# Reordering two ScalarE steps and two VectorE steps in an eight-core linear layer followed by an int8 layer

## The chip, the cores and the metric

The kernel runs on the 8 NeuronCores of one Trainium2 chip. Every core runs the same program on its own batch element of 512 rows, and no core waits for another. The metric is the device time in microseconds of the slowest core; less is better.

## The reference

Each batch element `x` (512 x 2048, float32) goes through a linear layer with a low-rank addition, and then through a linear layer whose two operands are quantised to int8:

```python
result = jnp.einsum('bsd,od->bso', x, weight)
low = jnp.einsum('bsd,bdr->bsr', x, lora_A[labeler_index])
y = result + jnp.einsum('bsr,or->bso', low, lora_B_w) * 0.5

amax = jnp.clip(jnp.max(jnp.abs(v), axis=-1, keepdims=True), 1e-8, None)   # v: weight2 and y, row by row
scale = amax / 127
q = jnp.clip(jnp.round(v / scale), -128, 127)

out = x + (y_q @ w2_q.T) * y_scale * w2_scale.T
```

`weight` and the second weight are 2048 x 2048, and the rank of the addition is 32.

## The kernel before, in words

Five engines run lists of instructions written out by hand, each in its order, and meet only at semaphores. TensorE is PE in the rows, VectorE is DVE, ScalarE is ACT, GpSimd is POOL, SyncE is SP, which issues most DMAs from one queue in order.

**First layer.** The output is made in 16 blocks of 128 columns (`k`), 512 rows wide, each in one PSUM bank. To keep float32 accuracy each operand is split into a high half and a low half (the rest), and three products are summed. Blocks 0 to 2 ("early") are multiplied in float32r straight from the loaded data. From block 3 on, operands are two float16 halves, for which they are first scaled by powers of two: `x` by `factor` (`x_scale(n)`, eight pieces, VectorE; then `x_high(n)` on ScalarE and `x_low(n)` on VectorE), and each block of `w` by its own `w_factor`. A block's factor takes these steps: ScalarE's `w_sum(k)` takes absolute values and sums (L425), GpSimd's `w_over_partitions(k)` reduces over partitions (L358), VectorE's `w_scales(k)` makes the factor (L607 to L612). Then ScalarE's `w_high(k)` (L430) and VectorE's `w_low(k)` (L616) write the halves, and `b_high`, `b_low` do the same for the block's part of the low-rank factor. `load_w(k + 2)` goes out when block k's `w_low` and `b_low` are done.

**Low-rank stack.** `lora_down` on TensorE makes the low-rank product in float32r while the early blocks run; ScalarE copies it to `low_parts`; TensorE spreads it over four groups of rows (`spread_low`, L907, between the matmuls of block 2); ScalarE copies the result to `low_stack` (L484), and VectorE's `stack_low` (L629) turns two groups into low halves. `lora_up` adds the product with the stack to every block; those of blocks 0 and 1 stand between the matmuls of block 2 (`early_up`).

**Taking y.** When a block is done, ScalarE takes it from its bank: `take_y(u)` writes absolute values to one of two PSUM buffers and copies y. For the three early blocks, VectorE has already written y (`take_early`), and `take_y(0)` to `take_y(2)` only write absolute values (L438). VectorE's `y_largest(u)` (L648 for u = 0, L651 after) keeps a running maximum. As there are two buffers, `take_y(u)` waits for `y_largest(u - 2)`. From block 13 on a block is done in two halves of 256 rows, first all first halves, then the second halves; such a half is a unit `u`.

**Second weight, meanwhile.** Its 16 blocks are quantised within the same loops: VectorE's `w2_largest(j)` (L656), GpSimd's reduction (L363), VectorE's `w2_scales(j)` (L662 to L668), ScalarE's `round_w2(j)` (L447). A turn of VectorE's loop for k is: `w_low(k)`, `b_low(k)`, the waiting `y_largest`, `w2_largest(k - 5)`, `w_scales(k + 1)`, `w2_scales(k - 5)`. After the loop VectorE makes the scales of y and quantises y, and TensorE runs 16 units of the second layer (L937).

Of the kernel before, what the change touches and what calls it, by code (L numbers as in the profile page):

```python
# [48 lines left out]
def build_program(nc, T, D, R, L):  # L49
# [24 lines left out]
    TOGETHER, EARLY = 2, 3  # L74
# [24 lines left out]
    with ExitStack() as ctx:  # L99
# [13 lines left out]
        def sem(name):  # L113
            return ctx.enter_context(nc.semaphore(name))
# [83 lines left out]
        early_used = sem("early_used")  # L198
# [40 lines left out]
        def piece(n):  # L239
            return slice(n * CP, (n + 1) * CP)  # L240
# [5 lines left out]
        def w_block(k):  # L246
            return w_third[:, :] if k == TOGETHER else w_raw[:, raw_slot(k), 0:ROW]
# [4 lines left out]
        def wait_w_loaded(engine, k):  # L252
            engine.wait_ge(w_loaded[raw_slot(k)], DMA * ((k - EARLY) // RAW_SLOTS + 1))
# [7 lines left out]
        def scratch(k):  # L261

            if k < EARLY + 2:
                return w_halves[k - EARLY][:, 1, :, :]
            return w2_ints[:, NQ - 1, :, BANK - P:BANK]
# [127 lines left out]
        def _(act):  # L393
# [10 lines left out]
            def x_high(n):  # L404
                act.wait_ge(x_scaled, n + 1)
                copy(x_halves[:, 0, piece(n), :], x_raw[:, piece(n), :], ACT.Copy).then_inc(x_high_ready, 1)
# [10 lines left out]
            def b_high(k):  # L417
                if k >= B_SLOTS:
                    act.wait_ge(y_done, k - B_SLOTS + 1)
                scale = {} if k < EARLY else {"scale": w_factor[:, k:k + 1]}  # L420
                copy(b_stack[:, k % B_SLOTS, :], b_rows(k), ACT.Copy, **scale).then_inc(b_high_ready, 1)

            def w_sum(k):
                wait_w_loaded(act, k)
                copy(scratch(k), w_block(k).rearrange("p (c n) -> p c n", c=C), ACT.Abs, accum_out=w_top[:, k:k + 1]  # L425
                     ).then_inc(w_top_ready, 1)

            def w_high(k):
                act.wait_ge(w_factor_ready, k - EARLY + 1)
                copy(half(k, 0), w_block(k), ACT.Copy, scale=w_factor[:, k:k + 1]).then_inc(w_high_ready, 1)  # L430

            def take_y(u):
                k, first, n = units[u]
                if u >= 2:
                    act.wait_ge(y_tops_ready, u - 1)
                if u < EARLY:
                    act.wait_ge(y_early_taken, u + 1)
                    copy(abs_ps[u % 2][:, 0:n], y[:, k, first:first + n], ACT.Abs).then_inc(y_abs_ready, 1)  # L438
                else:
                    act.wait_ge(y_done, u + 1)  # L440
                    copy(abs_ps[u % 2][:, 0:n], unit_bank(u), ACT.Abs, scale=w_unscale[:, k:k + 1]).then_inc(y_abs_ready, 1)  # L441
                    copy(y[:, k, first:first + n], unit_bank(u), ACT.Copy, scale=w_unscale[:, k:k + 1]).then_inc(y_taken, 1)

            def round_w2(j):
                q, m = divmod(j, PER_Q)
                act.wait_ge(w2_scaled, j + 1)
                copy(w2_ints[:, q, :, m * P:(m + 1) * P].rearrange("p (c l) n -> p c l n", l=2),  # L447
                     w2_bytes[:, :, :, :].rearrange("p c n l -> p c l n"), ACT.Copy).then_inc(w2_rounded, 1)
# [29 lines left out]
            copy(low_parts[:, :], low_ps[:, :], ACT.Copy, scale=LORA_SCALING / 2).then_inc(low_copied, 1)  # L478
            x_high(1)
            x_high(2)  # L480
            act.wait_ge(early_used, TOGETHER)
            w_sum(3)
            act.wait_ge(low_spread, 1)
            copy(low_stack[:, :], spread_ps[:, :], ACT.Copy).then_inc(low_high_ready, 1)  # L484
            x_high(3)
            x_high(4)
            x_high(5)
            w_high(3)
# [7 lines left out]
            w_sum(5)  # L496
            w_high(5)
            b_high(5)
            w_sum(6)
            taken = 0  # L500
            while taken < done_with[LAG - SLOTS]:
                take_y(taken)
                taken += 1
            for k in range(LAG + 1, NB):
                while taken < done_with[k - SLOTS]:
                    take_y(taken)
                    taken += 1
                w_high(k)
                b_high(k)
                if k + 1 < NB:  # L510
                    w_sum(k + 1)

                if LAG < k < NB - 1:
                    round_w2(k - LAG - 1)
# [25 lines left out]
        def _(dve):  # L540
# [20 lines left out]
            def b_low(k):  # L561
                under, s = slice(P // 2, P), k % B_SLOTS
                b_under = b_stack[under, s, :]
                dve.wait_ge(b_high_ready, k + 1)
                if k < EARLY:
                    v.tensor_tensor(b_under, b_rows(k)[under, :], b_under.bitcast(F32), ALU.subtract).then_inc(b_ready, 1)
                else:
                    v.scalar_tensor_tensor(out=b_under, in0=b_rows(k)[under, :], scalar=w_factor[under, k:k + 1],  # L568
                                           in1=b_under.bitcast(F32), op0=ALU.mult, op1=ALU.subtract).then_inc(b_ready, 1)
# [21 lines left out]
            def x_scale(n):  # L591
                v.tensor_tensor(x_raw[:, piece(n), :], x_raw[:, piece(n), :],  # L592
                                factor[:, :].unsqueeze(1).to_broadcast([P, CP, T]), ALU.mult).then_inc(x_scaled, 1)
# [10 lines left out]
            def w_scales(k):  # L604
                at = slice(k, k + 1)
                dve.wait_ge(w_all_ready, k - EARLY + 1)
                step(v.tensor_scalar(w_power[:, at].bitcast(I32), w_all[:, at].bitcast(I32), EXPONENT_BITS, None,  # L607
                                     ALU.bitwise_and))
                step.settle()
                step(v.tensor_scalar(w_unscale[:, at], w_power[:, at], W_FLOOR, 1.0 / TOP, ALU.max, ALU.mult))  # L610
                step.settle()
                v.reciprocal(w_factor[:, at], w_unscale[:, at]).then_inc(w_factor_ready, 1)  # L612
# [12 lines left out]
            def stack_low():  # L625
                dve.wait_ge(low_high_ready, 1)
                for a in (1, 3):
                    rows = slice(a * QUAD, (a + 1) * QUAD)
                    last = v.tensor_tensor(low_stack[rows, :], spread_ps[rows, :], low_stack[rows, :].bitcast(F32), ALU.subtract)  # L629
                last.then_inc(low_stack_ready, 1)  # L630
# [12 lines left out]
            def y_largest(u):  # L643
                _, first, n = units[u]
                cols = slice(first, first + n)
                dve.wait_ge(y_abs_ready, u + 1)
                if u == 0:
                    v.tensor_copy(y_tops[:, cols], abs_ps[0][:, 0:n]).then_inc(y_tops_ready, 1)  # L648
                else:
                    dve.wait_ge(y_tops_ready, u)  # L650
                    v.tensor_tensor(y_tops[:, cols], abs_ps[u % 2][:, 0:n], y_tops[:, cols], ALU.max).then_inc(y_tops_ready, 1)  # L651
# [73 lines left out]
            x_scale(2)  # L725
            early_w_low(2)
            x_scale(3)
            stack_low()
            x_scale(4)
            x_scale(5)  # L730
            w_scales(3)
            b_low(2)
            x_scale(6)
# [263 lines left out]
```

## Time and profile before

| | us |
|---|---|
| median of 3 runs | 269.6 (269.38 to 270.18) |
| the profiled execution's own time | 270.88 |
| its span on the slowest core (core 6) | 268.8 |
| spans of cores 0 to 7 | 264.4, 265.3, 267.7, 266.2, 266.9, 265.5, 268.8, 267.3 |
| busy on core 6: PE, DVE, ACT, POOL | 254.4, 213.2, 145.7, 36.0 |

The span runs from the first to the last instruction of a core. Rows of the trace are of core 6 unless a row names another. Times in rows are microseconds from the span's start, and a bracket at a row's end is the engine's idle time before it and what ended that.

### The profile page before, as it was taken

How to read it: one execution, taken by the hardware profiler on the slowest of the kernel's cores; microseconds unless marked ns; L12 is line 12 of the kernel's file. 1: busy time of each engine (PE TensorE's matmuls, PEld its weight loads, DVE VectorE, ACT ScalarE, POOL GpSimd, SP SyncE). 2: the span in 40 equal slices, each digit the busy share in tenths (PEclk: the TensorE clock that was granted, in tenths of full speed). 3: DMA queues.
4: the chain of work that ended last, by engine and by line, in shares of the span. 5: the costliest groups of instructions: out<-in, count | busy, mean ns of one | idle time of the engine just before them, and what ended most of it. 6: DMA issues, size and time to landing. Idle time of an engine off the chain costs nothing.

```text
span 268.8 us, 3274 instructions; the slowest of 8 cores (264.4 to 268.8 us)
## 1 busy us (share of the span) xinstructions
PE 254.4 (95%) x1286; PEld 142.3 (53%) x1286; DVE 213.2 (79%) x244; ACT 145.7 (54%) x154; POOL 36.0 (13%) x47
## 2 busy tenths in 40 slices
PE   8999899999999499999999999996999999999994
PEld 3467568764444134444444444784898444444441
DVE  1555578599875999999999999999679899889443
ACT  2696854794507857767866957855317262222000
POOL 0030000000000322211212312211010106420000
PEclk9999999999999979999999999997999999999999
DMA  6999445059054186586586577514214639997322
GB/s 67 306 331 281 177 132 199 2 140 317 23 171 163 20 302 185 170 291 191 182 273 208 182 254 208 197 77 158 88 71 156 154 161 229 233 281 233 119 78 78
DMA packets 11326, 47.65 MB, mean 177 GB/s; under 512 B 1392, under 2 KB 1520, under 8 KB 7472
## 3 DMA queue, kind: packets, MB, share of 16 engines
q1 hardware_dynamic: 9792, 43.00, 50.2%
q0 software_dynamic: 1232, 2.36, 5.1%
q10 hardware_dynamic: 288, 2.10, 2.4%
q8 instruction: 10, 0.16, 0.2%
q14 instruction: 4, 0.03, 0.1%
HBM read 43.25 MB, written 4.19 MB: 176 GB/s over the span
## 4 chain that ended last, share of the span: by engine, by line
DVE 37%; PE 27%; DMA 12%; issue 11%; ACT 5%; SPq 4%; POOL 3%; DVEq 0%; ACTq 0%
PE bank L937 20%; DVE w_halves L616 10%; DVE w_part L656 9%; DMA x_raw<-xt 7%; DMA w_raw<-w 6%; DVE w_inverse L664 4%; DVE y_tops L651 3%; POOL w_scale L363 3%; PE low_ps L900 3%; DVE w_bytes L668 3%; SPq L285 2%; DVE x_raw L592 2%; SPq L280 2%; DVE b_stack L568 1%; PE bank L883 1%
## 5 line engine op out<-in xcount | busy, mean ns | idle before, releaser
L883 PE MATMUL bank<-x_halves,w_halves 128*128 128x512 f16 (+1 forms) x224 | 76.3, 340 | 7.0 <-DVE w_halves L616 7.0
L885 PE MATMUL bank<-x_halves,w_halves 128*128 128x512 f16 (+1 forms) x224 | 76.3, 341 | 0.0
L884 PE MATMUL bank<-x_halves,w_halves 128*128 128x512 f16 (+1 forms) x224 | 76.1, 340 | 0.0
L937 PE MATMUL bank<-w_ints,y_ints 128*128 128x512 bf16 x256 | 55.8, 379 | 0.0
L447 ACT ACTIVATE w_ints<-w_bytes 128x2048 bf16<-128x2048 int8 x16 | 30.4, 1900 | 25.0 <-DVE w_bytes L668 25.0
L937 PEld LDWEIGHTS bank<-w_ints,y_ints 128*128 128x128 bf16 x256 | 24.9, 98 | 29.6
L430 ACT ACTIVATE w_halves<-w_raw,w_factor 128x2048 f16<-128x2048 f32 x13 | 26.0, 2001 | 23.8 <-DVE w_factor L612 23.8
L668 DVE TENSOR_TENSOR w_bytes<-w_raw,w_inverse 128x2048 int8<-128x2048 f32 x16 | 36.7, 2292 | 0.6
L656 DVE TENSOR_REDUCE w_part<-w_raw 128x128 f32<-128x2048 f32 x16 | 36.4, 2277 | 0.1
L883 PEld LDWEIGHTS bank<-x_halves,w_halves 128*128 128x128 f16 x224 | 22.3, 99 | 25.6 <-issue 10.4
L885 PEld LDWEIGHTS bank<-x_halves,w_halves 128*128 128x128 f16 x224 | 22.2, 99 | 16.9 <-issue 0.7
L884 PEld LDWEIGHTS bank<-x_halves,w_halves 128*128 128x128 f16 x224 | 22.4, 100 | 16.0 <-issue 0.8
L616 DVE SCALAR_TENSOR_TENSOR w_halves<-w_raw,w_factor,w_halves 128x2048 f16<-128x2048 f32 x13 | 30.5, 2345 | 0.0
L425 ACT ACTIVATE w_ints<-w_raw 128x2048 bf16<-128x2048 f32 x11 | 21.0, 1909 | 16.1 <-DMA w_raw<-w 16.1
L358 POOL PARTITION_ALL_REDUCE w_all<-w_top x13 | 14.4, 1106 | 106.8 <-ACT w_ints L425 62.8
L363 POOL PARTITION_ALL_REDUCE w_scale<-w_part x16 | 11.4, 710 | 67.1 <-DVE w_part L656 67.1
L702 DVE SCALAR_TENSOR_TENSOR result<-bank,y_scale,w_scale 128x512 f32<-128x512 f32 x16 | 11.8, 748 | 10.6 <-PE bank L937 10.6
L664 DVE RECIPROCAL w_inverse<-w_scale 128x128 f32<-128x128 f32 x16 | 15.3, 953 | 0.6
L547 DVE TENSOR_TENSOR early_low<-x_raw,early_high 128x1024 fp32r<-128x1024 f32 (+1 forms) x10 | 10.1, 1012 | 6.4 <-ACT early_high L399 6.4
L867 PE MATMUL bank<-x_halves,w_halves 128*128 128x512 f16 x64 | 14.2, 379 | 0.0
L441 ACT ACTIVATE abs_ps<-bank,w_unscale 128x512 f32<-128x512 f32 (+1 forms) x16 | 9.0, 565 | 9.3 <-PE bank L893 8.4
L552 DVE TENSOR_TENSOR w_early<-w_raw,w_early 128x512 fp32r<-128x512 f32 x8 | 5.5, 691 | 9.8 <-ACT w_early L410 9.8
(94 smaller groups left out, 291.1 us busy)
## 6 DMA issues: line engine op xcount, KB each, us to landing
w_raw<-w SPq DMA_DIRECT2D x14, 1024.0 KB, 5.0
w_raw<-w SPq DMA_DIRECT2D x13, 1088.0 KB, 6.3
out<-result SPq DMA_DIRECT2D x16, 256.0 KB, 3.3
x_raw<-xt SPq DMA_DIRECT2D x6, 512.0 KB, 10.9
x_again<-x SPq DMA_DIRECT2D x4, 512.0 KB, 7.6
w_raw<-w ACTq DMA_DIRECT2D x2, 1024.0 KB, 7.8
result<-x POOLq DMA_DIRECT2D x8, 256.0 KB, 8.1
w_raw<-w SPq DMA_DIRECT2D x6, 256.0 KB, 8.6
```

The lines of the kernel that those rows point to most:

```text
L363: nc.gpsimd.partition_all_reduce(w2_scale[:, j * P:(j + 1) * P], w2_part[:, j % 2, :], P, bass.bass_isa.ReduceOp.max).then_inc(w2_top_read ...
L425: copy(scratch(k), w_block(k).rearrange("p (c n) -> p c n", c=C), ACT.Abs, accum_out=w_top[:, k:k + 1]).then_inc(w_top_ready, 1)
L430: copy(half(k, 0), w_block(k), ACT.Copy, scale=w_factor[:, k:k + 1]).then_inc(w_high_ready, 1)
L447: copy(w2_ints[:, q, :, m * P:(m + 1) * P].rearrange("p (c l) n -> p c l n", l=2), w2_bytes[:, :, :, :].rearrange("p c n l -> p c l n"), A ...
L616: v.scalar_tensor_tensor(out=half(k, 1), in0=w_block(k), scalar=w_factor[:, k:k + 1], in1=half(k, 0), op0=ALU.mult, op1=ALU.subtract).then ...
L656: v.tensor_reduce(w2_part[:, j % 2, :], w2_raw[:, at, :, :, :].rearrange("p c n l -> p n c l"), AX_XY, ALU.max, apply_absolute_value=True) ...
L664: step(v.reciprocal(w2_inverse[:, j % 2, :], scale))
L668: v.tensor_tensor(w2_bytes[:, :, :, :], w2_raw[:, j % RAW_SLOTS, :, :, :], w2_inverse[:, j % 2, :].unsqueeze(1).unsqueeze(3).to_broadcast( ...
L883: mm(bank, wh[:, c, :], x_halves[:, 0, c, cols], start=c == 0, stop=False)
L884: mm(bank, wh[:, c, :], x_halves[:, 1, c, cols], start=False, stop=False)
L885: mm(bank, wl[:, c, :], x_halves[:, 0, c, cols], start=False, stop=False)
L937: last = mm(bank[:, :], y_ints[:, c, t * P:(t + 1) * P], w2_ints[:, q, c, :], start=c == 0, stop=c == C - 1)
```

## The change

Four calls move; no instruction is added or taken away.

- ScalarE: the copy of the spread low-rank product to `low_stack`, with its wait, and `x_high(3)` go ahead of `w_sum(3)` and its wait.
- VectorE: `x_scale(4)` and `x_scale(5)` go ahead of `stack_low()`.
- ScalarE: `w_sum(6)` goes behind the first `take_y` calls, `take_y(0)` to `take_y(2)`.

```diff
             x_high(1)
             x_high(2)
-            act.wait_ge(early_used, TOGETHER)
-            w_sum(3)
             act.wait_ge(low_spread, 1)
             copy(low_stack[:, :], spread_ps[:, :], ACT.Copy).then_inc(low_high_ready, 1)
             x_high(3)
+            act.wait_ge(early_used, TOGETHER)
+            w_sum(3)
             x_high(4)
...
             b_high(5)
-            w_sum(6)
             taken = 0
             while taken < done_with[LAG - SLOTS]:
                 take_y(taken)
                 taken += 1
+            w_sum(6)
...
             x_scale(3)
-            stack_low()
             x_scale(4)
             x_scale(5)
+            stack_low()
             w_scales(3)
```

## Rows read from the trace of the kernel before

**Rows 1.** Spans and granted TensorE clock of the cores

```profile
core 6: 268.8 us, clock 0.987
core 7: 267.3 us, clock 0.984
```

**Rows 2.** Chain that ended last, in order of time: start, us, what

```profile
214.30 50.52 PE bank L937 x234
```

**Rows 3.** Timeline of PE: start, us, operation, idle before

```profile
48.18 1.02 PE L907 MATMUL spread_ps<-low_parts,spread 128*128 128x512 f32 x2
...
94.74 0.38 PE L883 MATMUL bank<-x_halves,w_halves 128*128 128x512 f16 x1 [4.38 <-DVE w_halves L616]
...
184.21 0.27 PE L883 MATMUL bank<-x_halves,w_halves 128*128 128x256 f16 x1 [2.65 <-DVE w_halves L616]
```

**Rows 4.** Timeline of DVE

```profile
50.08 1.39 DVE L629 TENSOR_TENSOR low_stack<-spread_ps,low_stack 32x512 fp32r<-32x512 f32 x2 [4.15 <-ACT low_stack L484]
...
53.78 0.15 DVE L607 TENSOR_SCALAR w_power<-w_all 128x1 int32<-128x1 int32 x1
...
56.94 2.35 DVE L616 SCALAR_TENSOR_TENSOR w_halves<-w_raw,w_factor,w_halves 128x2048 f16<-128x2048 f32 x1
...
78.49 0.35 DVE L568 SCALAR_TENSOR_TENSOR b_stack<-w_raw,w_factor,b_stack 64x128 fp32r<-64x128 f32 x1
83.46 0.69 DVE L648 COPY y_tops<-abs_ps 128x512 f32<-128x512 f32 x1 [4.62 <-ACT abs_ps L438]
...
88.79 0.23 DVE L662 TENSOR_SCALAR w_scale<-w_scale 128x128 f32<-128x128 f32 x1 [0.41 <-POOL w_scale L363]
...
92.25 2.35 DVE L616 SCALAR_TENSOR_TENSOR w_halves<-w_raw,w_factor,w_halves 128x2048 f16<-128x2048 f32 x1
...
181.72 2.35 DVE L616 SCALAR_TENSOR_TENSOR w_halves<-w_raw,w_factor,w_halves 128x2048 f16<-128x2048 f32 x1
```

**Rows 5.** Timeline of ACT

```profile
47.57 1.90 ACT L425 ACTIVATE w_halves<-w_raw 128x2048 f16<-128x2048 f32 x1
...
49.46 0.58 ACT L484 ACTIVATE low_stack<-spread_ps 128x512 fp32r<-128x512 f32 x1
...
52.76 2.19 ACT L406 ACTIVATE x_halves<-x_raw 128x1024 f16<-128x1024 f32 x2 [1.77 <-DVE x_raw L592]
54.86 1.99 ACT L430 ACTIVATE w_halves<-w_raw,w_factor 128x2048 f16<-128x2048 f32 x1
...
73.99 0.39 ACT L421 ACTIVATE b_stack<-w_raw,w_factor 128x128 fp32r<-128x128 f32 x1
80.94 1.91 ACT L425 ACTIVATE w_ints<-w_raw 128x2048 bf16<-128x2048 f32 x1 [6.56 <-DMA w_raw<-w]
...
82.84 1.10 ACT L438 ACTIVATE abs_ps<-y 128x512 f32<-128x512 f32 x2
...
90.61 1.89 ACT L425 ACTIVATE w_ints<-w_raw 128x2048 bf16<-128x2048 f32 x1
```

**Rows 6.** Timeline of POOL

```profile
83.03 0.35 POOL L358 PARTITION_ALL_REDUCE w_all<-w_top  x1 [11.55 <-ACT w_ints L425]
88.03 0.73 POOL L363 PARTITION_ALL_REDUCE w_scale<-w_part  x1 [4.65 <-DVE w_part L656]
92.69 2.12 POOL L358 PARTITION_ALL_REDUCE w_all<-w_top  x1 [3.94 <-ACT w_ints L425]
```

**Rows 7.** Busy by stretch: PE, PEld, DVE, ACT, POOL, granted clock, DMA share, GB/s

```profile
94.70:105.50 10.80, 10.76 (x43) 4.58 (x44) 10.18 (x12) 7.46 (x9) 2.29 (x3) 0.84 0.70 234
...
182.00:190.00 8.00, 5.79 (x38) 4.58 (x39) 7.36 (x8) 3.31 (x5) 0.71 (x1) 0.79 0.40 133
```

**Rows 8.** Line L291, loads of a block of w, on core 6

```profile
DMA to landing us min/median/max: 6.0/6.3/10.2
```

**Rows 9.** Timelines of core 7: DVE, then PE

```profile
81.19 0.69 DVE L648 COPY y_tops<-abs_ps 128x512 f32<-128x512 f32 x1 [3.57 <-ACT abs_ps L438]
...
181.94 0.37 PE L883 MATMUL bank<-x_halves,w_halves 128*128 128x256 f16 x1 [4.34 <-DVE w_halves L616]
```

## The prediction

> **What bounds the kernel now.** The spans of the cores come first: no die stands apart and the clock is 0.987 and 0.984 on cores 6 and 7 [rows 1]. Then the chain of waits, read from its end: the last 50.5 us are TensorE's second layer without a gap [rows 2], so what counts is when that stage can begin. The timeline of TensorE shows what is ahead of it: from the low-rank product on it is idle for long only twice, 4.38 us before block 6 and 2.65 us before the first half of block 15, both times for VectorE's `w_low` [rows 3]. VectorE's timeline tells why. From `w_low(6)` at 92.25 to `w_low(15)` at 181.72 lie nine turns of its loop, 89.47 / 9 = 9.94 us each, with a wait of only 0.4 us in a turn [rows 4]. The reader should see two things here: the loop is full, so it can't be compressed, and whatever starts it earlier moves `w_low(15)`, and with it TensorE's restart at 184.21, by the same amount. What starts it late is in rows 4 and 5 together: VectorE ends `b_low(5)` at 78.84, then sits idle for 4.62 us until `take_y(0)` on ScalarE; ScalarE runs that at 82.84, behind `w_sum(6)`, which had itself waited 6.56 us for block 6 of w to land at 80.94 [rows 4, 5]. ScalarE's queue holds work that is ready behind work that waits for a DMA.
>
> **w_sum(6) behind take_y(0) to take_y(2).** After it, ScalarE goes on to `take_y(0)` when `b_high(5)` ends at 74.38 [rows 5]. `take_y(1)` needs VectorE's `take_early(1)`, done before `w_low(5)`; `take_y(2)` needs `y_largest(0)`, which is queued on VectorE behind `w_low(5)` and `b_low(5)`. So here is the added wait: until 78.84 + 0.69 = 79.53, and 0.6 for the instruction itself, 80.1. Behind it stand `w_sum(6)`, GpSimd's reduction and `w_scales(6)`. The cover is the load: `w_sum(6)` can't begin before 80.94 anyway, which leaves 0.8 us.
>
> Two paths then lead to `w_scales` and `w2_scales(0)` (L662), which began at 88.79. VectorE's own: everything from `y_largest(0)` on follows without a pause but for 0.4 us of GpSimd, so it shifts from 83.46 to 78.84, by 4.62, which puts L662 at 84.17 [rows 4]. ScalarE's: `w_sum(6)` from 80.94 and GpSimd's 83.03 stay, that reduction ends at 83.38, the next one (0.73) at 84.11, and L662 can follow at about 84.15 [rows 5, 6]. The two are level, and the step is worth 4.6 us. It can't be more, as both would have to shorten.
>
> GpSimd's reduction for block 6 now runs against the end of VectorE's `w2_largest(0)`. Under `w_low` such a reduction took 2.12 us, and 0.35 beside an idle VectorE [rows 6]. If it were held until `w2_largest(0)` ends (about 83.3, start 83.03), it would cost 0.2: I keep 4.4 as the lower end and take 4.6.
> The Trainium skill ("SBUF — State Buffer", "Who interferes with whom") says that a VectorE instruction with two SBUF inputs keeps GpSimd's reads out while a `tensor_reduce` never does; the 2.12 us under `w_low`, which has two such inputs, agrees. By that rule the sum has 4.6, without it 4.4.
>
> The end of `w_low(6)` moves from 94.6 to 90.0 or a little less, before the 90.36 (94.74 - 4.38) at which TensorE is free [rows 3, 4]. So the first stall goes altogether. That alone saves nothing: TensorE then only arrives earlier at `w_low(15)`, and waits there.
>
> **The stack's two edits.** The low-rank copy (L484) began at 49.46, behind `w_sum(3)`. The spread matmuls end at 48.18 + 1.02 = 49.2 [rows 3]. ScalarE is free at 47.67 and now waits 1.5 us for them, with `x_high(3)`, `w_sum(3)` and `x_high(4)` behind; the copy begins 0.25 earlier, not more. Then 0.5 (copy), 1.0 (`x_high(3)`) and 2.0 (`w_sum(3)`, L425 and its 0.1 to 0.2 tail): `w_sum(3)` ends at 52.7 instead of 49.56, and `x_high(4)` starts at 52.6 against 52.76, after the 1.77 us that ScalarE had spent waiting for VectorE there [rows 5]. On VectorE, `x_scale(4)` and `x_scale(5)` fill 2.36 of the 4.15 us for which `stack_low` had kept it idle; `stack_low` then runs from 49.9 to 51.3 as before, and VectorE waits for the later `w_sum(3)`: GpSimd 52.8 to 53.15, `w_scales(3)` at 53.2 against 53.78 [rows 4]. Behind it stand `b_low(2)`, `x_scale(6)`, `x_scale(7)` and, on SP, the first two loads of the second weight. `w_high(3)` loses the 0.2 us hidden inside the pair of `x_high` before it and starts about 0.4 earlier than 54.86; `w_low(3)` follows it at about 56.5 against 56.94. I take 0.4 us of gain for `w_low(3)`, thus for the load of block 5 behind it, for `w_low(4)`, for the load of block 6, and so for both paths of the other step. Ends: 0.6 gained (all of `w_scales(3)`), or 1.2 lost, if GpSimd's reduction for block 3 took the 2.12 us of the slowest row instead of 0.35 [rows 6]. VectorE is idle when it runs, which is the case of the 0.35 rows, so the value is near the first end. For TensorE nothing changes: it needs the stack at 53.2 and gets it at 51.3.
>
> **The tail.** TensorE's second stall becomes longer. From block 6's start to the end of the half before block 15 were 184.21 - 2.65 - 94.74 = 86.8 us, of which the lower clock after the first stall (0.84 over 10.8 us) cost 1.7 [rows 3, 7]. From 90.36 that work now ends at 175.5; `w_low(15)` releases TensorE at 184.21 - 5.0 = 179.2: a stall of 3.7 us instead of 2.65. After the 2.65 us the granted clock was 0.79 over 8 us, which is part of the 84.6 us from restart to span's end on core 6; core 7, with 4.34 us of stall, needed 85.4 [rows 1, 3, 7, 9]. So between 0 and 0.8 us are given back; a stall in between gets 0.4.
> By the Trainium skill ("TensorE: Matmul & The Clock Gate", "Part 1: The HAM clock gate") half speed is the default and an idle stretch brings it back; the drops behind both stalls agree. It makes the tail a place where a lead can shrink, the first rival below.
>
> **Sum.** 4.6 + 0.4 - 0.4 = 4.6 us. The profiled span goes from 268.8 to 264.2 and the profiled time from 270.88 to 266.3, as the 2.1 us around the span stay. That execution was 1.3 us above the median of the runs; against the median the same 4.6 give **265.0 us**.
>
> **Rivals.**
> 1. *The slowest core gains less.* Core 7 idled only 3.57 us before `y_largest(0)` [rows 9], and the clock may stay low longer after the longer stall. With core 7's 3.57 + 0.4 or with the full 0.8 given back, and some of each, 3.3 to 4.1 us remain: 265.9. For it: the slowest core is not the same in each execution. Against: core 7 would end at 263.3, before core 6's 264.2.
> 2. *TensorE decides after all.* If its matmuls set the end, the gain would be the stall and its slow clock, 4.38 + 1.7 = 6.1: 263.5. Against: the second stall shows that TensorE waits, and it grows.
> 3. *The stack's edit loses its 1.2 us*: 4.6 - 1.2 - 0.4 = 3.0 remain: 266.6.
> 4. *The lead is lost in the nine turns*: 269.6. It would need turns that are paced by loads. A landing takes 6.3 us in the median against 9.94 for a turn [rows 4, 8], and VectorE waits only for GpSimd.
> 5. *Slower: block 7's load is late.* It goes out behind `b_low(5)`, at 78.4 after the change, and `w_sum(7)` used it at 90.61, 11.8 us after the issue; that cover shrinks to some 7.5 us [rows 4, 5]. `w_sum(7)` stands ahead of `round_w2(0)`, and its factor is needed on VectorE at about 92.8, 2.5 us after its start. So a landing of more than 12 us delays `w_low(7)` one for one, and one of over 17.5 makes the kernel slower by 0.8 or more (270.5 for 17.6). The longest was 10.2, the median 6.3 [rows 8].
>
> **How the numbers follow.** Forecast 0.69 (own range 264.4 to 265.5); rivals 1 to 5: 0.16, 0.04, 0.05, 0.02, 0.04. The range reaches to rivals 1 to 3 with 0.2 to 0.3 for the spread of a median (the three runs lie within 269.38 to 270.18): 263.3 to 266.9, which leaves out under 2 in 10. A change of 0.3% (0.8 us) is about what can be told from none: faster 0.94, same 0.02, slower 0.04.
>
> **What would show it.** Right: `y_largest(0)` directly behind `b_low(5)`, near 78.5; no stall of TensorE at block 6 and no lower clock there; L662 first at 83.8; turns still of 9.94; `w_low(15)` starting at 176.7; a second stall of 3 to 4 us; L484 at 49.2 and `w_low(3)` near 56.5. Wrong: a turn over 10 us, an idle ScalarE before `w_sum(7)` that reaches `w_scales(7)`, a second stall that vanishes, or a restart of TensorE whose way to the end is over 85.4 us.

## The result: 3 to 4 us faster, and the profile after

| | before | after |
|---|---|---|
| first measurement, median of 4 runs each | 269.89 us (269.38 to 270.52) | 266.71 us (265.11 to 268.01) |
| ratio, 95% interval | | 0.987 (0.9835 to 0.9906) |
| second measurement (label e10_after_third) | 270.7 us (median of 10) | 266.44 us (median of 6) |
| ratio, 95% interval | | 0.9856 (0.9818 to 0.9893) |

The ratio is the time after divided by the time before. The change makes the kernel faster by 3.2 us in the first measurement and by about 4 in the second. The forecast was 4.6 us, and 265.0 us in a range of 263.3 to 266.9: 266.71 lies inside that range, near its upper end, and outside the forecast's own range of 264.4 to 265.5. Executions in which some cores ran at a lower clock throughout, or that took over 1.5% longer than the fastest of their kernel, are left out of all comparisons, and such cores out of all means over cores.

The spans say first that the slowest core is another one, and that the cores differ in clock:

```profile
core 3: 260.4 us, clock 1.000
core 4: 265.9 us, clock 0.978
...
core 6: 263.2 us, clock 0.994
```

So the rows after are of core 4, now the slowest (those of before, [rows 3 to 6], are of core 6). VectorE on core 4: start, us, operation, idle before. Lines are those of before, but for the copy to `low_stack`, which is L482 here and was L484.

```profile
51.42 1.39 DVE L629 TENSOR_TENSOR low_stack<-spread_ps,low_stack 32x512 fp32r<-32x512 f32 x2 [1.68 <-ACT low_stack L482]
54.78 0.15 DVE L607 TENSOR_SCALAR w_power<-w_all 128x1 int32<-128x1 int32 x1 [1.96 <-POOL w_all L358]
...
58.05 2.35 DVE L616 SCALAR_TENSOR_TENSOR w_halves<-w_raw,w_factor,w_halves 128x2048 f16<-128x2048 f32 x1
...
79.05 0.35 DVE L568 SCALAR_TENSOR_TENSOR b_stack<-w_raw,w_factor,b_stack 64x128 fp32r<-64x128 f32 x1
79.44 0.69 DVE L648 COPY y_tops<-abs_ps 128x512 f32<-128x512 f32 x1
...
81.64 2.28 DVE L656 TENSOR_REDUCE w_part<-w_raw 128x128 f32<-128x2048 f32 x1
...
84.77 0.23 DVE L662 TENSOR_SCALAR w_scale<-w_scale 128x128 f32<-128x128 f32 x1 [0.41 <-POOL w_scale L363]
...
177.71 2.34 DVE L616 SCALAR_TENSOR_TENSOR w_halves<-w_raw,w_factor,w_halves 128x2048 f16<-128x2048 f32 x1
```

The 4.62 us of [rows 4] are gone: `y_largest(0)` (L648) follows `b_low(5)` (L568) at once. From `w_low(3)` to the first L662 it now takes 26.7 us, where core 6 had needed 88.79 - 56.94 = 31.85. New is the wait of 1.96 us ahead of `w_scales(3)` (L607). ScalarE on core 4 shows the order behind both:

```profile
50.79 0.60 ACT L482 ACTIVATE low_stack<-spread_ps 128x512 fp32r<-128x512 f32 x1 [1.57 <-PE spread_ps L907]
51.29 1.05 ACT L406 ACTIVATE x_halves<-x_raw 128x1024 f16<-128x1024 f32 x1
52.23 1.90 ACT L425 ACTIVATE w_halves<-w_raw 128x2048 f16<-128x2048 f32 x1
...
80.16 0.60 ACT L438 ACTIVATE abs_ps<-y 128x512 f32<-128x512 f32 x1 [3.36 <-DVE y_tops L648]
80.70 1.89 ACT L425 ACTIVATE w_ints<-w_raw 128x2048 bf16<-128x2048 f32 x1
```

ScalarE waits 1.57 us for the spread product and only then sums block 3. Later `take_y(2)` waits 3.36 us for `y_largest(0)`, as forecast, and `w_sum(6)` starts behind it with no wait for its load. GpSimd on core 4, whose first row is the sum of block 3:

```profile
54.36 0.38 POOL L358 PARTITION_ALL_REDUCE w_all<-w_top  x1 [38.05 <-ACT w_halves L425]
...
70.58 1.45 POOL L358 PARTITION_ALL_REDUCE w_all<-w_top  x1 [8.04 <-ACT w_ints L425]
82.78 0.35 POOL L358 PARTITION_ALL_REDUCE w_all<-w_top  x1 [10.74 <-ACT w_ints L425]
...
88.67 2.12 POOL L358 PARTITION_ALL_REDUCE w_all<-w_top  x1 [3.93 <-ACT w_ints L425]
```

The one at 82.78 lies wholly inside VectorE's `w2_largest(0)` (81.64 to 83.9) and takes 0.35 us, the same as beside an idle VectorE. TensorE has no stall at block 6 any more. It stalls once, ahead of block 15; the row is of core 4:

```profile
180.20 0.37 PE L883 MATMUL bank<-x_halves,w_halves 128*128 128x256 f16 x1 [3.29 <-DVE w_halves L616]
```

Seven of the eight cores stall there for 3.3 us, core 1 for 4.0, and what follows differs. Stretches around that restart, of core 4 and then of core 3 (columns as in [rows 7]):

```profile
80.00:95.00 15.00, 15.00 (x71) 6.77 (x69) 13.68 (x19) 11.45 (x13) 3.92 (x4) 1.00 0.49 170
...
175.00:180.20 5.20, 1.91 (x19) 1.57 (x16) 5.13 (x4) 3.56 (x5) 0.00 (x0) 0.90 0.23 60
180.20:190.00 9.80, 9.80 (x64) 7.60 (x65) 7.68 (x9) 2.48 (x6) 0.71 (x1) 0.71 0.30 104
```

```profile
174.00:177.35 3.35, 0.07 (x2) 0.03 (x2) 3.32 (x3) 2.38 (x3) 0.00 (x0) 1.00 0.38 98
177.35:187.00 9.65, 9.65 (x89) 8.67 (x90) 7.94 (x10) 3.85 (x6) 0.71 (x1) 1.00 0.29 105
```

On core 4 the clock is at its lower level for part of the next 10 us (the levels are 1.2 and 2.4 GHz, and 0.71 of full speed is the average), on core 3 it stays at 2.4 GHz. From the restart to the end core 4 needs 265.9 - 180.2 = 85.7 us, core 3 83.05.

To see where the time went, each core's span is cut at two instructions of VectorE that all kernels have: `a_low` (L621) and `w_low(15)` (the last L616). Means over the eight cores, from the timelines of each:

| us | start to L621 | L621 to w_low(15) | of it to w_low(3) | w_low(15) to end | span |
|---|---|---|---|---|---|
| before | 35.23 | 144.34 | 20.63 | 86.94 | 266.51 |
| after | 35.70 | 139.94 | 20.20 | 87.34 | 262.97 |
| before, core 6 (slowest) | 36.31 | 145.41 | 20.63 | 87.08 | 268.8 |
| after, core 4 (slowest) | 37.86 | 139.85 | 20.19 | 88.19 | 265.9 |

The stretch in the middle, where the change is, became 4.4 us shorter on average. The slowest core's gain there was 5.6 (145.41 - 139.85), but core 4 began the middle 1.55 later than core 6 had (that stretch lies ahead of everything that was changed, and ScalarE waits for loads of x and w in it; over the profiles of all kernels the latest core lies between 36.0 and 37.9) and its end took 1.1 longer: 5.6 - 1.55 - 1.1 = 2.9, the difference of the two spans.

Core 6 itself, for which the prediction's sum was worked out, gained more than the forecast: its middle went from 145.41 to 139.87 us and its span from 268.8 to 263.2. Besides the 4.62 us and 0.4 for the stack, its wait ahead of `w_scales(5)` (L607) became 0.55 us shorter; VectorE on core 6, before and then after:

```profile
71.51 0.15 DVE L607 TENSOR_SCALAR w_power<-w_all 128x1 int32<-128x1 int32 x1 [0.79 <-POOL w_all L358]
70.36 0.15 DVE L607 TENSOR_SCALAR w_power<-w_all 128x1 int32<-128x1 int32 x1 [0.24 <-POOL w_all L358]
```

Over the cores this wait is 0.24 to 0.79 us before and 0.24 to 0.99 after, so it isn't shown that the change shortened it.

### The profile page after: what moved, and what is told of

Its sections match the earlier page's. It is cut to its first block, busy times and chain, and to the rows that moved or that the text cites. A ratio compares the mean times of both kernels' runs of the same rounds, so it can differ in the third digit from the quotient of the medians.

```text
span 265.9 us, 3267 instructions; the slowest of 8 cores (260.4 to 265.9 us)
## 1 busy us (share of the span) xinstructions
PE 253.7 (95%) x1279; PEld 143.5 (54%) x1286; DVE 213.2 (80%) x244; ACT 145.8 (55%) x154; POOL 29.7 (11%) x47
## 4 chain that ended last, share of the span: by engine, by line
DVE 38%; PE 35%; issue 10%; DMA 7%; POOL 4%; ACT 2%; SPq 2%; DVEq 0%; ACTq 0%
PE bank L937 20%; DVE w_halves L616 11%; DVE w_part L656 9%; DMA x_raw<-xt 4%; DVE w_inverse L664 4%; DVE y_tops L651 3%; POOL w_scale L363 3%; DVE w_bytes L668 3%; PE low_ps L900 3%; DMA w_raw<-w 3%; PE bank L813 2%; PE bank L810 2%; PE bank L818 2%; DVE b_stack L568 2%; PE bank L883 2%
## 5 line engine op out<-in xcount | busy, mean ns | idle before, releaser
L616 DVE SCALAR_TENSOR_TENSOR w_halves<-w_raw,w_factor,w_halves 128x2048 f16<-128x2048 f32 x13 | 30.5, 2345 | 0.0
L358 POOL PARTITION_ALL_REDUCE w_all<-w_top x13 | 8.2, 633 | 113.7 <-ACT w_ints L425 68.2
L810 PE MATMUL bank<-early_high,w_early 128*128 128x512 f32 x32 | 10.8, 441 | 2.6 <-ACT early_high L399 2.5
```

Source lines behind the costliest of these rows:

```text
L616: v.scalar_tensor_tensor(out=half(k, 1), in0=w_block(k), scalar=w_factor[:, k:k + 1], in1=half(k, 0), op0=ALU.mult, op1=ALU.subtract).then ...
```

## The experiments

Middle and end mean the two stretches of that table, as means over the cores of the profiled execution, and they are compared with those of the table. The times are those of single executions; times "before" are of the kernel before, measured beside them on the same chip.

**w_sum(6) alone.** Only this edit is made:

```diff
-            w_sum(6)
             taken = 0
             while taken < done_with[LAG - SLOTS]:
                 take_y(taken)
                 taken += 1
+            w_sum(6)
```

> Only w_sum(6) behind take_y(0) to take_y(2), the stack's edits left out. Theory: this step carries nearly all of the gain; the stretch from a_low (L621) to the start of w_low(15) was 143.5 to 145.5 us on the cores before and 139.85 after, and should be 140.2 to 140.3 here, 0.4 longer than after; y_largest(0) directly behind b_low(5). Time 267.1 (ratio to before 0.988 to 0.990). Rival (the stack's edits cost something that the whole change had to pay, which is why it gained 3.2 and not 4.6): stretch at or under 139.5, time 265.3 or less.

Measured: 266.21, 266.5 and 266.81 us, before 270.15 and 270.21. The middle is 140.40 us (140.26 to 140.93), the end 86.9. VectorE on core 6:

```profile
36.50 1.22 DVE L621 TENSOR_TENSOR a_stack<-a_raw,a_stack 128x1024 fp32r<-128x1024 f32 x1
...
57.14 2.35 DVE L616 SCALAR_TENSOR_TENSOR w_halves<-w_raw,w_factor,w_halves 128x2048 f16<-128x2048 f32 x1
...
78.72 0.69 DVE L648 COPY y_tops<-abs_ps 128x512 f32<-128x512 f32 x1
...
177.00 2.34 DVE L616 SCALAR_TENSOR_TENSOR w_halves<-w_raw,w_factor,w_halves 128x2048 f16<-128x2048 f32 x1
```

This edit carries 144.34 - 140.40 = 3.9 us of the middle's 4.4, and `w_low(3)` stays 20.6 us behind L621. The rival, that the stack's edits cost something, falls for the middle: it is 0.5 longer without them. In time this edit alone can't be told from the whole change (265.11 to 268.01 in the first measurement).

**The stack's edits alone.** `w_sum(6)` stays where it was; the copy, `x_high(3)` and the two `x_scale` move as in the change.

> Only the stack's edits (copy of the spread product ahead of w_sum(3), two x_scale ahead of stack_low); w_sum(6) stays ahead of take_y(0). Theory: w_low(3) starts 20.2 us after a_low (L621) instead of 20.6, the idle of 3.2 to 4.8 us before y_largest(0) stays, both of TensorE's stalls stay; time 269.5 (ratio 0.998). Rival (moving w_sum(3) back costs as much as it brings or more): w_low(3) at 20.6 us or later, time 269.9 to 270.9.

Measured: 269.53 and 269.88 us (before 270.15 and 270.21), too few and too close to decide between theory and rival by the time. The middle is 143.65 us, the end 87.5. Core 6:

```profile
35.31 1.23 DVE L621 TENSOR_TENSOR a_stack<-a_raw,a_stack 128x1024 fp32r<-128x1024 f32 x1
52.26 0.15 DVE L607 TENSOR_SCALAR w_power<-w_all 128x1 int32<-128x1 int32 x1 [1.96 <-POOL w_all L358]
55.53 2.35 DVE L616 SCALAR_TENSOR_TENSOR w_halves<-w_raw,w_factor,w_halves 128x2048 f16<-128x2048 f32 x1
...
80.15 0.69 DVE L648 COPY y_tops<-abs_ps 128x512 f32<-128x512 f32 x1 [3.26 <-ACT abs_ps L438]
```

`w_low(3)` comes 20.2 us behind L621, the 0.4 of the sum, and the idle time before L648 stays. But VectorE waits 1.96 us for the sum of block 3: what the two `x_scale` gained is nearly all lost again there.

**The second stall filled.** In the changed kernel TensorE runs 14 matmuls whose result nothing reads, ahead of the first half of block 15:

```diff
+            def fill(turns):
+                for c in range(turns):
+                    mm(spread_ps[:, :], x_halves[:, 0, c % C, 0:P], x_halves[:, 0, c % C, :], start=True, stop=True)
...
             for u in range(5, UNITS):
+                if u == 15:
+                    fill(14)
...
```

> The changed kernel with 14 extra matmuls (operands that lie there, result not used, about 3.0 us) ahead of the first half of block 15, so that TensorE does not sit idle for the 3.3 us of its second stall. Theory (part of the lead was given back by the lower clock after that stall): granted clock 1.00 from 175 us on all cores, TensorE's restart to the span's end 83.1 us as on core 3 after, which alone kept its clock, instead of 84.6 to 85.7 on the others; time 264.9 (266.7 less 1.5 to 2.6). Rival (the tail is paced by VectorE, loads or the stores, not by the clock): the way from restart to end stays over 84.6, time 266.7 or more.

Measured: 264.24 and 264.6 us (before 270.15 and 270.21). The end is 85.53 on average (85.42 to 85.89) instead of 87.34, and the way from restart to end 82.9 to 83.4; the middle is 139.89. Core 4, the slowest here too, its timeline and then its stretches:

```profile
176.11 3.20 PE L891 MATMUL spread_ps<-x_halves 128*128 128x512 f16 x14
179.56 0.27 PE L883 MATMUL bank<-x_halves,w_halves 128*128 128x256 f16 x1 [0.25 <-DVE w_halves L616]
```

```profile
175.00:179.50 4.50, 4.31 (x26) 2.26 (x23) 4.47 (x3) 2.86 (x5) 0.00 (x0) 1.00 0.26 69
179.50:190.00 10.50, 10.44 (x96) 9.40 (x97) 8.66 (x13) 3.91 (x6) 0.71 (x1) 1.00 0.34 126
```

Work that computes nothing makes the kernel about 2 us faster (two executions, against medians of 266.4 and 266.7 us for the changed kernel). That shows the cause: the 1.8 us that the end loses on average are the lower clock after the stall, not VectorE, loads or stores. In the later profiled execution of the changed kernel the end loses 1.2.

**The copy kept behind w_sum(3).** The changed kernel with ScalarE's stack edit undone, VectorE's kept:

```diff
-            act.wait_ge(low_spread, 1)
-            copy(low_stack[:, :], spread_ps[:, :], ACT.Copy).then_inc(low_high_ready, 1)
-            x_high(3)
             act.wait_ge(early_used, TOGETHER)
             w_sum(3)
+            act.wait_ge(low_spread, 1)
+            copy(low_stack[:, :], spread_ps[:, :], ACT.Copy).then_inc(low_high_ready, 1)
+            x_high(3)
```

> The changed kernel with ScalarE's copy to low_stack put back behind w_sum(3), so w_sum(3) is early again, while VectorE keeps its two x_scale ahead of stack_low. Theory (in the changed kernel VectorE waits 2 us for the later w_sum(3), so half of the stack's edit works against the other half): w_scales(3) follows stack_low at once, w_low(3) 18.5 us after a_low (L621) instead of 20.2, the whole loop 1.7 us earlier, the stretch from L621 to w_low(15) 138.2, the second stall 1.6 us and the clock after it kept on most cores; time 263.2 (1.7 from the loop, 1 to 2.5 from the clock). Rival (the copy ahead of w_sum(3) is what the stack's edit gained by): w_low(3) at 20.2 or later, time 266.7 or more.

Measured: 261.88, 262.5, 262.6 and 265.21 us (before 270.15 and 270.21). VectorE on core 6 (its L621 was at 36.07), and TensorE's second stall:

```profile
49.84 1.39 DVE L629 TENSOR_TENSOR low_stack<-spread_ps,low_stack 32x512 fp32r<-32x512 f32 x2 [1.88 <-ACT low_stack L484]
51.26 0.15 DVE L607 TENSOR_SCALAR w_power<-w_all 128x1 int32<-128x1 int32 x1
...
54.57 2.35 DVE L616 SCALAR_TENSOR_TENSOR w_halves<-w_raw,w_factor,w_halves 128x2048 f16<-128x2048 f32 x1
```

```profile
176.71 0.27 PE L883 MATMUL bank<-x_halves,w_halves 128*128 128x256 f16 x1 [1.60 <-DVE w_halves L616]
```

`w_scales(3)` now follows `stack_low` without a wait, `w_low(3)` comes 18.5 us behind L621, the middle is 138.19 us and the stall 1.6 to 1.8 us over the cores. All eight cores keep their clock after it (granted 1.00), and the end is 85.41 to 85.58. Two gains out of one edit undone: 1.7 us in the middle, 1.85 in the end (87.34 - 85.49).

**The same once more, for an interval**, beside the changed kernel on the same chip:

> The kernel with the copy kept behind w_sum(3) once more, beside the changed kernel on the same chip, for an interval. Theory: 262.5 where before has 270 (ratio 0.972), 3 to 5 us under the changed kernel; cores end between 257 and 261. Rival (the first executions were lucky): 265 or more.

Measured: median 262.42 us of 6 runs, before 270.7, ratio 0.9723 (0.9679 to 0.9766). The changed kernel on that chip has 0.9856 (0.9818 to 0.9893), so the intervals don't touch: this version beats both kernels, the changed one by 4.0 us. Its middle is 138.16 us on average, its end 85.55.

**The changed kernel twice more.** In the first of these two runs no execution is left to compare:

> The changed kernel again, for its own spread. Theory: the stretch from a_low (L621) to w_low(15) is 139.9 us on all cores; the way from w_low(15) to the span's end 85.4 to 88.2 by core, depending on the clock after the second stall; what differs between executions is when a_low starts on the latest core (36 to 38) and which clock that core meets; time 265 to 268. Rival (something else in the middle varies): stretches that differ by over 0.5 us between cores.

No time follows from it. The four cores that can be used ended between 261.3 and 264.1 us, with middles of 139.8 to 139.9 and ends of 87.0 to 88.2. The second ran beside the run of the last paragraph:

> The changed kernel once more. Theory: 265 to 268, ratio to before 0.983 to 0.991, mean span of the undisturbed cores 262.5 (before 266.3); stretch from a_low to w_low(15) 139.9 on them. Rival (the 3.2 us of the first measurement were low by chance, the sum's 4.6 holds): ratio 0.983 or less.

Measured: 266.44 us, ratio 0.9856; the middle 139.80 to 139.86 us on all cores, the end 85.45 to 88.26. The rival's bound of 0.983 lies inside the interval, so times alone don't exclude it. Over ten executions of each kernel (of before those measured beside this run, of the changed one this run's six and the four of the first measurement) the mean of the cores' spans is 266.2 and 262.3 us, and the slowest core's span 268.7 and 264.5 on average. So the change is worth about 4 us here. The 3.2 us of the first measurement lie inside this run's interval, too.

**The two x_scale alone.** The kernel before with VectorE's stack edit and nothing else:

> The kernel before with one edit alone: x_scale(4) and x_scale(5) ahead of stack_low on VectorE; ScalarE's list as before. Theory (this edit carries all that the stack's edits can gain, and more than the two together): w_low(3) 18.5 us after a_low (L621), against 20.6 before and 20.2 with both stack edits; the idle before y_largest(0) stays at 3 to 5 us; the end 2.1 us earlier, 267.8 where before has 269.9. Rival (the copy ahead of w_sum(3) is needed for a gain): w_low(3) at 20.2 or later, 269.5 or more.

Measured: 267.36 and 269.14 us, before 269.74 to 272.36 in four. Core 6, VectorE and then TensorE:

```profile
35.71 1.23 DVE L621 TENSOR_TENSOR a_stack<-a_raw,a_stack 128x1024 fp32r<-128x1024 f32 x1
...
54.21 2.35 DVE L616 SCALAR_TENSOR_TENSOR w_halves<-w_raw,w_factor,w_halves 128x2048 f16<-128x2048 f32 x1
...
80.94 0.69 DVE L648 COPY y_tops<-abs_ps 128x512 f32<-128x512 f32 x1 [4.47 <-ACT abs_ps L438]
```

```profile
181.71 0.37 PE L883 MATMUL bank<-x_halves,w_halves 128*128 128x256 f16 x1 [4.35 <-DVE w_halves L616]
```

`w_low(3)` comes 18.5 us behind L621: this edit alone gains 2.1 there, and with ScalarE's half only 0.4. The middle is 142.11, 2.2 less than before. But the second stall is 4.3 us on every core and the end 87.93, 1.0 more than before, so about half of it is given back in this execution. The mean of the cores' spans is 265.1 us here and 264.1 in the other one, against 266.2 in the four of before: of the forecast 2.1 us, 1.1 and 2.1 were seen.

**The first stall filled.** The kernel before, with 18 such matmuls ahead of block 6:

> The kernel before with 18 extra matmuls (3.9 us, result not used) ahead of block 6, so that TensorE doesn't sit idle in its first stall. Theory (the first stall and the lower clock behind it are off the path, as VectorE's w_low(15) sets the restart): clock 1.00 behind block 6, a second stall longer by what TensorE no longer loses there, no gain: 269.9 within 0.8. Rival (TensorE's lost clock behind the first stall counts): 1.7 us faster, 268.2.

Measured: ratio 1.0022 (0.9956 to 1.0089), 269.52 to 272.37 us. Core 0:

```profile
90.31 4.06 PE L891 MATMUL spread_ps<-x_halves 128*128 128x512 f16 x18
...
183.86 0.37 PE L883 MATMUL bank<-x_halves,w_halves 128*128 128x256 f16 x1 [4.32 <-DVE w_halves L616]
```

Now TensorE never idles at block 6 and its clock is 1.00 behind it, and nothing is gained: it waits longer at block 15 (4.32 us on this core; 3.65 on average over the cores, where it was 3.15 before). The first stall and its clock were off the path.

**Both: the copy kept, the second stall filled.** Six extra matmuls in the 1.6 us:

> The kernel with the copy kept behind w_sum(3) (the fastest so far), with 6 extra matmuls (1.3 us) in its second stall of 1.6 us. Theory (a stall of 1.6 us costs no clock on most cores, the way from w_low(15) to the end is already 85.4 to 85.6): no change, 262.5 within 0.8, except that single executions with a lowered clock no longer occur. Rival (a short stall costs clock too): 261.5 or less.

Measured: 261.92 and 262.22 us, the end 85.40 to 85.49. No change that two executions could tell.

## Why the prediction was right in its mechanism and too large in its size

**What sets the end: right.** VectorE's turns are 9.94 us in every kernel, `w_low(15)` moved with `y_largest(0)`, and TensorE's first stall was worth nothing by itself, which filling it showed.

**w_sum(6): the mechanism right, the term mis-sized.** "The step is worth 4.6 us" was read from core 6 of one execution. Before, L648 came 2.5 us behind the start of `w_sum(6)` on each core, so its idle time was set by how late block 6 landed there: 3.25 to 4.80 us, 3.95 on average. The step alone took 3.9 off the middle. For core 6 the 4.62 us were right; what failed is the step from this core to the slowest one. Core 6 had nearly the largest value, which is part of why it was the slowest. After the change all cores run nearly the same middle (139.8 to 140.6 us), and the slowest is another one: core 4, which began the middle latest (37.86) and had one of the longest ends (88.19). "It can't be more" didn't hold for core 6 either, whose middle gained 5.5. With 3.95 in the sum, 3.95 + 0.4 - 0.4 = 3.95, against the 3.9 by which the mean span fell over ten executions. The prediction's first rival (0.16, 265.9 us) comes nearest: it named a smaller gain on the slowest core, for a shorter idle time and for a clock that stays low longer, and both were seen. That the slowest core can also begin later stood in it only as "the slowest core is not the same in each execution".

**The cover of w_sum(6): gone, and it cost nothing.** Of the 0.8 us that were to be left between `take_y(2)` and the load, nothing was left on seven of the eight cores: block 6 had landed when `take_y(2)` ended. But on core 4 the reduction ended at 82.78 + 0.35 = 83.13, still ahead of VectorE's own `w2_largest(0)` (83.9). Only core 1 still waited for the load, for 0.8 us.

**GpSimd beside w2_largest(0): the upper value.** On core 4 the reduction took 0.35 us inside `w2_largest(0)`, so the 4.6 of the sum holds here and not the 4.4. By the Trainium skill ("SBUF — State Buffer", "Who interferes with whom") a `tensor_reduce` doesn't keep GpSimd out, and a VectorE instruction with two SBUF inputs does; the rows on core 4 agree, with 0.35 us beside the one and 1.45 and 2.12 us beside `x_low` and `w_low`.

**The stack's edits: 0.4 forecast, 0.43 measured** (20.63 to 20.20), and the new wait of VectorE for `w_sum(3)` was named. What was not seen is that VectorE's half alone is worth 2.1 in the same place, so that ScalarE's half costs 1.7. The trace of before showed it. `stack_low` ended at 50.08 + 1.39 = 51.47 [rows 4], and GpSimd's reduction for block 3 was long done then:

```profile
49.70 0.38 POOL L358 PARTITION_ALL_REDUCE w_all<-w_top  x1 [33.09 <-ACT w_halves L425]
```

Moving `w_sum(3)` back by 3.1 us made this reduction the last to arrive (54.36 on core 4, with `w_scales(3)` at 54.78).

**The tail: 0.4 forecast, 0.4 on average, 1.1 between the slowest cores.** The stall became 3.3 us, not 3.7. The bound of 0.8 came from one core with a longer stall (85.4 us from restart to end), and 85.7 to 85.8 occurs: a way of over 85.4 us was one of the prediction's own signs of being wrong, and core 4 shows it. The 0.4 was read off between the ways behind stalls of 2.65 and 4.34 us, but the way to the end doesn't follow the length of the stall (83.0 to 85.8 us behind 3.3 us). In the later execution the end is 86.73 on average, 0.2 less than before. So it was in part luck that the first average came out at 0.4. By the Trainium skill ("TensorE: Matmul & The Clock Gate", "Part 1: The HAM clock gate") idling brings half speed back. The lower clock behind the 3.3 us of core 4 agrees, and the filled stall shows its price; core 3 kept its clock behind the same 3.3 us.

**The other rivals.** TensorE did not become the bound, the stack's edits lost nothing in the middle (GpSimd's reduction for block 3 took 0.38 us, not the 2.12 of the third rival), the turns kept their 9.94 us, and block 7's load was not late: loads of w landed after 5.2 to 8.5 us on core 4.

What stays open is why the cores begin the middle 2 to 4 us apart. It lies ahead of the change and was not tried.

## What to carry to other kernels

When every core runs the same program, read a wait that depends on a load on all cores before it becomes a term: the slowest core's is a selected value. Two edits with one aim can work against each other, so cost each alone: making one operand earlier is of no use if the other one that its consumer needs is pushed back. And after a gain that makes TensorE wait longer, look at the granted clock behind the longer stall; part of the lead can be given back there.

## What the runs showed of the hardware

The same stall doesn't cost the same. In two executions of the changed kernel 15 of 16 cores stall for 3.3 us, without matmuls: on 3 of them the clock stayed at 2.4 GHz (ends of 85.5 us) and on 12 it was lowered (86.7 to 88.3). Behind 1.6 to 1.8 us it stayed on all 16 cores in the two profiles with the copy kept (85.4 to 85.7). Behind 4.3 us it was lowered on all eight with the two `x_scale` alone (87.6 to 88.2). The length alone doesn't decide: in the kernel before, the clock was lowered behind 2.65 us on four cores (granted 0.66 to 0.72 over the next 5 us, ends of 86.8 to 87.1), and core 2 kept 1.00 behind 3.75 us with `w_sum(6)` alone (85.5). What does decide it, no run here shows.
